# Attention operands stored as nine product rows, and loaded with 12 transfers per group of heads

## What was changed

The scratch tensors hold nine planes per channel instead of three. Each query or key chunk is stored with four transfers that write the planes in the order of the products, so that each part is written as many times as it has products (a key part by a broadcast source). A head's 72 rows can then be loaded as one block (even heads) or two (odd heads). The counts that the engines wait for follow.

```diff
-    k.qs = nc.dram_tensor("q_parts", (PARTS, C, TOK), BF16, kind="Internal").ap()
-    k.ks = nc.dram_tensor("k_parts", (PARTS, C, TOK), BF16, kind="Internal").ap()
+    k.qs = nc.dram_tensor("q_products", (PARTS * PARTS, C, TOK), BF16, kind="Internal").ap()
+    k.ks = nc.dram_tensor("k_products", (PARTS * PARTS, C, TOK), BF16, kind="Internal").ap()
...
-PRODUCTS = (((0, 0, 3, 0), (24, 0, 2, 1), (40, 0, 3, 2), (64, 2, 3, 1)),
-            ((64, 0, 3, 0), (88, 0, 2, 1), (104, 0, 1, 2), (0, 1, 3, 2), (16, 2, 3, 1)))
+Q_PARTS = ((0, 0, 3), (3, 0, 2), (5, 0, 3), (8, 2, 1))
+K_PARTS = ((0, 0, 3), (3, 1, 2), (5, 2, 3), (8, 1, 1))
+STORES = 16 * len(Q_PARTS)
+ROW_BLOCKS = (((0, 0, PARTS * PARTS),), ((64, 0, SIX), (0, SIX, PARTS * PARTS)))
+LOADS = 16 * 2 * (QH // 2) * sum(len(blocks) for blocks in ROW_BLOCKS)
...
-        for row, i0, i1, j in PRODUCTS[h % 2]:
-            mine = slice(row, row + (i1 - i0) * DH)
-            sp.dma_start(k.qop[g][mine, place(h), :], k.qs[i0:i1, chans, at]).then_inc(k.loaded[g], 16)
-            sp.dma_start(k.kop[g][mine, place(h), :], bcast(k.ks[j, chans, at], 0, i1 - i0)).then_inc(k.loaded[g], 16)
+        for row, i0, i1 in ROW_BLOCKS[h % 2]:
+            for dst, src in ((k.qop, k.qs), (k.kop, k.ks)):
+                sp.dma_start(dst[g][row:row + (i1 - i0) * DH, place(h), :],
+                             src[i0:i1, chans, at]).then_inc(k.loaded[g], 16)
...
-                                sp.wait_ge(stored[u][w], 16)
-                            sp.dma_start(scratch[:, :, bass.ds((2 * it + u) * CH, CH)].rearrange("a c t -> c a t"),
-                                         parts[u][w][:, :, :]).then_inc(stored[u][w], 16)
+                                sp.wait_ge(stored[u][w], STORES)
+                            for row, i, wide in (K_PARTS if w else Q_PARTS):
+                                src = (bcast(parts[u][w][:, i, :], 1, wide) if w
+                                       else parts[u][w][:, i:i + wide, :])
+                                sp.dma_start(scratch[row:row + wide, :, bass.ds((2 * it + u) * CH, CH)]
+                                             .rearrange("a c t -> c a t"), src).then_inc(stored[u][w], 16)
```

More of the change, by code:

```diff
@@ L36 @@
 SIX = 6
-LOAD_BLOCKS = 18
 TWO_ONES = float(np.uint32(0x3F803F80).view(np.float32))
@@ L468, in _ @@
                     for w in range(2):
-                        sp.wait_ge(stored[u][w], 16 * (NCH // 2))
+                        sp.wait_ge(stored[u][w], STORES * (NCH // 2))
             @block.vector
@@ L582, in pair @@
                             if not first:
-                                act.wait_ge(stored[u][w], 16 * it)
+                                act.wait_ge(stored[u][w], STORES * it)
                             nc.scalar.activation(parts[u][w][:, 0, :], turn[w][:, 2, :] if rope else bank_q[w],
@@ L759, in attention @@
         out_ps = [k.bank[SCORES + half % OUTS] for half in range(2)]
-        LOADS = 16 * 2 * LOAD_BLOCKS
         def ring(job, parity):
```

## What the kernel has to compute

```python
# layer 0
q = (x @ W_dq.T @ W_uq.T).reshape(B, T, nh, hs).transpose(0, 2, 1, 3)
q_lat = jnp.einsum('bhtd,hdl->bhtl', q, k_eff)
attn = jnp.einsum('bhtl,bsl->bhts', q_lat, c_kv) / math.sqrt(hs)
...
# layer 1
q, k = (_rope(q, cos, sin), _rope(k, cos, sin))
scores = jnp.einsum('bhqd,bhkd->bhqk', q, k)
weights = jax.nn.softmax(scores / jnp.sqrt(jnp.float32(dh)), axis=-1)
```

## Baseline

| what | value |
|---|---|
| time, median of 3 runs (lowest to highest) | 2092.48 us (2091.36 to 2093.94) |
| time of the profiled execution, and its span | 2094.0 us, 2092.3 us |
| TensorE (PE) busy | 1621.5 us, 77% of the span |
| VectorE (DVE) busy | 1550.9 us, 74% |
| ScalarE (ACT) busy | 966.0 us, 46% |
| GpSimd (POOL) busy | 472.4 us, 23% |
| DMA, SyncE's queue | 46,846 packets, 58.39 MB, 8.7% of 16 engines' span |
| HBM | 47.40 MB read, 14.70 MB written |

### Profiler output for the unedited kernel

One profiled execution on the slowest core, in us unless ns is written; L12 is line 12 of the kernel. 1 busy time (PEld: TensorE's weight loads), 2 busy tenths in 40 slices (PEclk: granted clock), 3 DMA queues, 4 the chain that ended last, 5 costly groups with the idle time before them and its releaser, 6 DMA issues. The chain is left out here.

```text
span 2092.3 us, 40860 instructions
## 1 busy us (share of the span) xinstructions
PE 1621.5 (77%) x15078; PEld 941.1 (45%) x15078; DVE 1550.9 (74%) x5324; ACT 966.0 (46%) x1687; POOL 472.4 (23%) x877
## 2 busy tenths in 40 slices
PE   4628999999983228279999999865569889889898
PEld 3302333333331124123333333332468788788898
DVE  1737777777755959377777777548998898898961
ACT  0504666766672004046667666743432542542440
POOL 0601233223334776212222222240000000000000
PEclk9957999999997559579999999986557757667676
DMA  5321111111000002211111110000000000000000
GB/s 120 137 77 47 45 44 40 39 44 44 28 2 1 0 20 89 79 48 45 42 40 39 45 43 29 2 1 1 2 2 7 7 2 7 7 2 7 7 7 6
DMA packets 52371, 65.49 MB, mean 31 GB/s; under 512 B 10046, under 2 KB 32391, under 8 KB 51599
## 3 DMA queue, kind: packets, MB, share of 16 engines
q1 hardware_dynamic: 46846, 58.39, 8.7%
q10 hardware_dynamic: 5328, 4.52, 0.9%
HBM read 47.40 MB, written 14.70 MB: 30 GB/s over the span
## 5 line engine op out<-in xcount | busy, mean ns | idle before, releaser
L903 ACT ACTIVATE probs<-psum 128x512 f32<-128x512 f32 x1152 | 622.7, 596 | 419.1 <-PE psum L1002 418.1
L842 DVE TENSOR_REDUCE neg_two<-psum 128x2 f32<-128x1024 f32 (+3 forms) x480 | 495.7, 1078 | 141.5 <-PE psum L959 141.5
L797 POOL TENSOR_SCALAR_AFFINE_SELECT probs<-probs 128x256 f32<-128x256 f32 (+1 forms) x640 | 230.8, 361 | 759.3 <-ACT probs L903 743.2
L1002 PE MATMUL psum<-qop,kop 112*128 112x512 bf16 (+7 forms) x1536 | 355.7, 334 | 5.9 <-ACT probs L903 5.3
L1783 PE MATMUL psum<-x_wts,x_hot_a 128*64 128x16 f16 x4096 | 339.2, 314 | 19.3 <-DVE x_gel L1658 10.8
L1783 PEld LDWEIGHTS psum<-x_wts,x_hot_a 128*64 128x64 f16 x4096 | 339.1, 271 | 22.2 <-issue 16.3
L1023 PE MATMUL psum<-probs,vop 128*32 128x512 f32 (+3 forms) x3072 | 309.1, 497 | 4.0 <-ACT out_sb L910 2.7
L842 DVE TENSOR_REDUCE neg_max<-psum 128x2 f32<-128x768 f32 (+3 forms) x224 | 194.3, 916 | 97.3 <-PE psum L959 96.1
L1002 PEld LDWEIGHTS psum<-qop,kop 112*128 112x128 bf16 (+1 forms) x1536 | 100.2, 98 | 290.7 <-ACT probs L903 226.2
L959 PE MATMUL psum<-kop,qop 48*128 48x512 bf16 (+3 forms) x1536 | 187.9, 346 | 50.5 <-DVE Y L879 28.0
L947 PE MATMUL psum<-mask_a,ident 128*128 128x128 bf16 x1024 | 106.4, 229 | 118.7 <-PEq L448 52.5
(11 more groups left out here) (220 smaller groups left out, 1793.1 us busy)
## 6 DMA issues: line engine op xcount, KB each, us to landing
qop<-q_parts SPq DMA_DIRECT2D x192, 48.0 KB
kop<-k_parts SPq DMA_DIRECT2D x192, 48.0 KB
q_parts<-parts SPq DMA_DIRECT2D x16, 384.0 KB, 2.6
k_parts<-parts SPq DMA_DIRECT2D x16, 384.0 KB, 2.6
qop<-q_parts SPq DMA_DIRECT2D x192, 32.0 KB
kop<-k_parts SPq DMA_DIRECT2D x192, 32.0 KB
qop<-q_parts SPq DMA_DIRECT2D x192, 16.0 KB
kop<-k_parts SPq DMA_DIRECT2D x192, 16.0 KB
```

The costliest lines, as they stand in the source:

```text
L797: nc.gpsimd.affine_select(out=blocks, in_=blocks, compare_op=ALU.is_ge, fill=0.0, base=0, pattern=[[0, blocks.shape[1]], [1, P]], channel_ ...
L842: ins = nc.vector.tensor_reduce(dst, ring_pair(job)[:, :, at:at + len(pairs) * w] .rearrange("p b (i k) -> p b i k", k=w), AX.X, ALU.max, ...
L903: nc.scalar.activation(probs[:, n % PBUF, :], score[n % SCORES], ACT.Exp, scale=float(DH) ** -0.5).then_inc(exped, 1)
L1002: last = nc.tensor.matmul(score[n % SCORES][:, at:at + wide], kop[quad % NG][rows, place(h), key * P:(key + 1) * P], qop[quad % NG][rows, ...
```

## On the chip

The kernel now needs 0.86% more time.

The changed kernel takes 2111.0 us (median of 4 runs, 2107.83 to 2113.26) against 2092.94 us for the kernel before, run beside it (4 runs, 2091.36 to 2093.94). The ratio is 1.0086, with a 95% interval of 1.0068 to 1.0103: 18 us slower. The profiled execution took 2107.83 us, with a span of 2106.1 us.

What follows compares the result with a forecast made beforehand. The prediction took tripled store bytes on the DMA engines to set the pace of layer 0's projection: 2092.5 + 12 (layer 0) - 2 (layer 1) = 2102 us, 2092 to 2116 in 8 cases of 10; slower by over 0.2%: 0.76.

Steps and rivals of the forecast that it cites:

- The main cause: Projection stores: nine planes instead of three, 18.9 MB per layer, 1.7 times what the DMA engines can carry in layer 0.
- Full use of the DMA engines at about 333 GB/s: While layer 0 stores: engines 57% busy at 190 GB/s, so full use is about 333 GB/s.
- Twelve us of issue off the path in each layer: Hand-over from projection to attention: twelve loads at 0.83 us take 10 us, so about 12 us of issue leave the path.
- later groups of loads gain nothing: In attention, later groups load while VectorE's maxima set the pace; nothing was expected from their issue.
- the time of layer 0's stage: Layer 0's projection: stores and first loads take 60 us from 80.22 us, plus 2.5 us: 143 us, 12 us later.
- layer 1's gain of 2 us: Layer 1's hand-over: last four stores need 14.2 us instead of 4.7, against 12 us of issue saved: about 2 us earlier.
- layer 1's stores would just fit: Layer 1's projection: a DMA share of 32% becomes 96%, which just fits.
- The rival, that the engines would carry the tripled stores: Both layers keep the 12 us of issue, about 2069 us; chance of faster by over 0.2%: 0.11.
- The two ways named for a worse time: Small stores run below 333 GB/s, or larger loads take longer to issue; no size or separate chance given.

## Review

### Why the prediction was right, and where its size was off

The prediction was 2102 us, 9.5 us slower than before; measured were 2111.0 us, 18.1 us slower. The direction and the mechanism were right, and the cost was about half of what came. Both misses below go the same way, so nothing cancelled.

**The main cause was forecast and is shown.** The change stores 18.9 MB per layer in place of 6.3, and in layer 0 the DMA engines cannot carry that in the time in which the projection makes it: they are 101% busy at 332 GB/s while they store, against 58% at 195 GB/s before. With the nine-plane stores alone, loads left as they were, the kernel took 2135.8 us: 42 us lost. With the 12 loads alone, in the change's blocks of 8 rows but from other rows of the three planes, so that the products are not the reference's, it took 2070.3 us: 22 us gained. It is the bytes far more than the number of transfers: with nine planes (all copies of one part) written by one transfer in place of four it took 2107.6 us, 3 to 4 us less than the change, and with the old bytes cut into four transfers 4.4 us more than in one.

**Full use of the DMA engines at about 333 GB/s** was worked out from 190 GB/s at 57%, and the trace after reads 332 at 101%. A share well below one, scaled by the bytes, told that the limit would be passed. The scaling rests on packets that take as long when there are three times as many, and they do: 48.7 ns for 1 KB before, 49.4 ns after.

**Twelve us of issue off the path in each layer** came as said: the first group's loads take 10.1 and 9.5 us to issue in place of 21.9 and 21.8. That a load of up to 72 rows would cost no more than the dearest small one shown, 0.83 us, was assumed and not known; it came to 0.70 to 1.05 us. That later groups of loads gain nothing fits as well: behind the hand-over TensorE's list of waits names no load, before or after.

**The step that failed in size is the time of layer 0's stage.** The prediction put all its bytes in one sum, 60 us at the full rate plus 2.5 us, as if stores would still be moving while SyncE issues the loads. Measured are 67.1 us from the first store to attention. While the queue is full each store's issue is itself held back, 3.4 us for the four stores of a tensor's chunk, so SyncE cannot run far ahead; when it turns to the loads, little is left in the queue. That lasts 2.8 us; the rest of the 10.1 us carries only loads, which use 39% of the engines' time, and over the whole the DMA engines are 53% busy, at 166 GB/s. At 332 GB/s the same bytes would have taken 5 us, so about 5 us were lost there, against a miss of 4.4 us in this layer (16.6 us measured, 12.2 forecast). With these loads issued by ScalarE the engines stayed full until about 138 us, and the stage still lasted 65.0 us, so the lost 5 us are not all to be had by that: towards the end of the stage the share fell to 0.56 and then to 0.22.

**The second miss is layer 1's gain of 2 us**, which became a loss of 1.4 us. That layer 1's stores would just fit, with the engines 96% busy, was right (95% measured), and the loads' issue and the last stores' longer tail moved as said, by -12.3 and +9.5 us. What was left out is that SyncE comes to the loads later: the third pass's last two tensors take 6.2 us from their first issue to the first load, in place of 2.0. The whole stretch from the first store to the first load grew by 4.2 us. With the nine planes stored by one transfer in place of four this stretch was 38.6 us, as before the change, and the two stages together were 4.0 us shorter than the change's: the issue of four transfers per tensor was a cost of some 4 us that the prediction put at nothing.

**The rival, that the engines would carry the tripled stores** and the time fall to 2069 us, fell with the 101%. Its price was right: 2070.3 us is what the loads alone bring. The two ways named for a worse time were not the reason either: the stores did run at 332 GB/s, and the larger loads were issued in the 10 us forecast.

**Shown in part:** why the end of a stage is uneven. In a kernel with the old stores and 12 loads of three blocks each, 2080.5 us, the loads ran at 79 GB/s with 21% of the engines' time, and their issue was held back all the same; three engines of 16 are 19%, and three packets at once are what its trace shows for 77% of that stretch. The last 7.6 us of layer 0's stage had three packets at once for 53% of the time too, mostly those of stores. The Trainium skill, "DMA: Bandwidth & Descriptors", section "Why a DMA increments its semaphore by 16 and not by 1", says that such a transfer is spread over the largest number of engines, up to 16, that divides the outermost count of both its sides. By that rule a load of three blocks uses three engines and one of nine blocks nine; the trace agrees for the three, and the 10 us between the two shapes go the same way. The packets in the traces do not name their engine, so it is argued, not shown, that the engines which finish last are those that carried the loads.

### What to carry to other kernels

Before fewer, larger loads are bought with more stored bytes, take the DMA share in the window where the stores run, and scale it by the bytes: 0.58 times three can't be had, whatever the mean over the span says (8.7% here). Then sum the stage along the queue in its order, stores, loads, stores, each with the issue or the data, whichever is longer; one sum of bytes over the full rate is too short, since what is issued in between leaves the engines part idle. For layer 0 here, at 333 GB/s, that is 42.5 us of stores, 10.1 us of loads' issue, 14.2 us of stores and 2.5 us to land: 69 us, an estimate, against 67.1 us measured, where the one sum gave 62.7 us. And if the issue of many small loads is the cost, fewer loads without more bytes are worth looking for: on the loads' side alone 12 in place of 36 brought 22 us here, though in a kernel that left out the right products, so a layout that gives them without more bytes is still to be found.

### What was not expected of the hardware

- A transfer's issue takes its time from the queue: one store of a tensor's chunk was issued in 0.36 us with room in the queue, and four stores of the change take 2.37 us at first and 3.4 us once the queue is full.
- The number of blocks in a load counts: with the same bytes and the same number of loads, nine blocks of 8 rows let them go at 0.70 to 0.92 us of issue each, and three blocks of 24 rows were held back at up to 2.07 us, with 10 us between the two kernels. Mostly three packets were under way at once where the loads had three blocks, three to nine where they had nine, six or three.
- A store cut by channels keeps the DMA engines busier for the same bytes: 0.88 at 188 GB/s in four pieces of 32 channels, with 75 ns for a packet of 1 KB, 0.58 at 195 GB/s in one of 128, with 48.7 ns.
- Moving the first 12 loads of each layer from SyncE's queue to ScalarE's made the issue of both queues slower while both ran: about 1.1 us for the middle one of ScalarE's loads in layer 0, where SyncE's took 0.73, and 5.47 and 4.55 us for SyncE's last two groups of four stores, which took 3.4 us elsewhere. The 16 DMA engines are shared. The Trainium skill, "DMA: Bandwidth & Descriptors", section "Issuing engines are not separate DMA queues", says so too, and that issuing from several engines saves only the issuing time; the trace agrees: of some 10 us of issue moved per layer, 2.0 and 2.5 us were saved.
